# POOL makes the exact 1/std and the shift from chunk 1 on, and the opening runs in another order

**Profiler page.** The page is one execution under the profiler, slowest core; times in us unless marked ns, Lnnn a source line. Parts: engine busy times, 40 slices in busy tenths (PEclk is TensorE's granted clock), DMA queues, the critical chain, the costliest instruction groups (busy, mean ns, idle before and its releaser), DMA issues.

```text
span 113.7 us, 3234 instructions
## 1 busy us (share of the span) xinstructions
PE 104.9 (92%) x1304; PEld 94.5 (83%) x1304; DVE 91.3 (80%) x207; ACT 66.1 (58%) x140; POOL 56.5 (50%) x59
## 2 busy tenths in 40 slices
PE   6960999799999999999999999999999999999990
PEld 6940977579878797969698999999998999999980
DVE  0749973979999999999783341999999999997961
ACT  5162560449595959595982252244499699998000
POOL 8959199905344352617097404000046719999300
PEclk9999656999999999999999999999999999999999
DMA  2899700599499979800000000000000001666795
GB/s 85 248 357 175 197 5 12 135 355 324 69 152 153 164 94 136 133 6 0 0 0 0 6 0 6 6 6 0 6 6 6 3 0 49 215 213 219 265 334 186
DMA packets 29053, 12.30 MB, mean 108 GB/s; under 512 B 19270, under 2 KB 29040, under 8 KB 29040
## 3 DMA queue, kind: packets, MB, share of 16 engines
q1 hardware_dynamic: 29040, 12.11, 44.6%
HBM read 7.78 MB, written 4.33 MB: 106 GB/s over the span
## 4 chain that ended last, share of the span: by engine, by line
PE 87%; DMA 4%; DVE 4%; ACT 1%; SPq 1%; issue 0%
PE y_ps L753 10%; PE xT_ps L753 10%; PE pT_ps L666 8%; PE pT_ps L658 8%; PE pT_ps L659 7%; PE o_ps L682 7%; PE o_ps L683 7%; PE xT_ps L648 5%; DMA W<-in_L_attn_W_dram 4%; PE pT_ps L766 2%; PE xT_ps L700 2%; DVE xn L497 2%; PE pT_ps L774 2%; PE pT_ps L768 2%; PE xT_ps L766 2%; PE o_ps L766 2%
## 5 line engine op out<-in xcount | busy, mean ns | idle before, releaser
L280 POOL TENSOR_TENSOR x<-x,ffn 128x512 f32<-128x512 f32 x16 | 20.3, 1295 | 26.7 <-ACT ffn L334 26.7
L286 POOL TENSOR_TENSOR lo<-p,hi 128x512 fp32r<-128x512 f32 x14 | 18.0, 1300 | 18.4 <-ACT hi L410 18.4
L488 DVE STREAM_TRANSPOSE p<-pT_ps 128x512 f32<-128x512 f32 x16 | 16.6, 1110 | 5.2 <-PE pT_ps L666 5.2
L305 ACT ACTIVATE xn<-x,shift,rstd 128x256 f32<-128x256 f32 x26 | 13.7, 591 | 7.8 <-DVE shift L475 7.8
L584 DVE STREAM_TRANSPOSE p<-T 128x512 f32<-128x512 f32 x16 | 16.9, 1089 | 0.0
L682 PE MATMUL o_ps<-wT,hi 128*128 128x256 f32 x64 | 16.2, 291 | 0.0
L683 PE MATMUL o_ps<-wT,lo 128*128 128x256 f32 x64 | 15.5, 281 | 0.0
L658 PE MATMUL pT_ps<-hi,W1h 128*128 128x512 f32 x32 | 13.8, 433 | 0.7 <-ACT hi L327 0.7
L440 DVE BATCH_NORM_STATS2 stats<-x 128x6 f32<-128x256 f32 x32 | 11.3, 411 | 3.5 <-DMA x<-n_L_attn_input_data_dram 3.5
L659 PE MATMUL pT_ps<-hi,W1l 128*128 128x512 f32 x32 | 13.6, 425 | 0.0
L327 ACT ACTIVATE hi<-xT_ps 128x512 fp32r<-128x512 f32 x16 | 9.3, 588 | 6.2 <-PE xT_ps L700 6.2
(11 more groups left out here) (97 smaller groups left out, 215.2 us busy)
## 6 DMA issues: line engine op xcount, KB each, us to landing
out_dram<-x SPq DMA_DIRECT2D x15, 256.0 KB, 2.2
x<-n_L_attn_input_data_dram SPq DMA_DIRECT2D x7, 512.0 KB, 6.3
T<-padded_taps SPq DMA_DIRECT2D x8, 256.0 KB
x<-n_L_attn_input_data_dram SPq DMA_DIRECT2D x2, 256.0 KB, 2.8
W<-in_L_attn_W_dram SPq DMA_DIRECT2D x2, 256.0 KB, 4.8
ffn<-in_L_ffn_weight_dram SPq DMA_DIRECT2D x1, 256.0 KB, 5.8
out_dram<-x SPq DMA_DIRECT2D x2, 128.0 KB, 2.0
T<-padded_taps SPq DMA_DIRECT2D x4, 56.0 KB
```

The costliest lines, as they stand in the source:

```text
L280: nc.gpsimd.tensor_tensor(at, at, ffn[u][:, :].rearrange("p (t c) -> p t c", t=2), ALU.add).then_inc(ffn_added[u], 1)
L286: nc.gpsimd.tensor_tensor(ylo[h][k % PAIRS][:, :], yT[h][:, k * N:(k + 1) * N], yhi[h][k % PAIRS][:, :].bitcast(f32), ALU.subtract).then_i ...
L305: return nc.scalar.activation(xn[j][:, t, :], x[:, k * CH + t, :], ACT.Identity, bias=shift[j][:, t:t + 1], scale=rstd[j][:, t:t + 1])
L488: V.transpose(dst.rearrange("p r b n -> p (b n) r"), pT_ps[h][:, :].rearrange("p (n i) -> p n i", i=L)[:, :, ::-1]).then_inc(p_done[h], 1)
```

**Timings so far.**

| | before |
|---|---|
| median of 3 runs | 116.28 us (115.55 to 116.89) |
| the profiled execution | 115.59 us |
| its span, first to last instruction | 113.7 us |
| busy PE / DVE / ACT / POOL | 104.9 / 91.3 / 66.1 / 56.5 us |
| share of TensorE in the chain that ended last | 87% |
| share of DVE in that chain | 4% |
| mean granted TensorE clock | 0.970 |
| normalisation of two tiles by DVE, chunk 2 | 0.73 us |
| five clears of T by POOL, from 19.17 us | 3.47 us |

**Task.**

```python
xn = _layernorm(x, axis=-1)                       # (x - mean) / sqrt(var + 1e-5)
p = jnp.matmul(xn, W1) + bias1
p = _fsmn_memory(p, memory_weights)               # per channel: 40 taps over time, plus memory_weights[0] * the rest
attn = jnp.matmul(p, W2) + bias2
delta = 0.7 * jnp.mean(jnp.abs(w))
w_ternary = jnp.where(w > delta, 1.0, jnp.where(w < -delta, -1.0, 0.0))
ffn = jnp.einsum('bsd,od->bso', xn, w_ternary * alpha) + bias
out = x + attn + ffn
```

**Change tried.** Five things are moved.

- From chunk 1 on, POOL instead of DVE computes 1/std (one Newton step) and the shift, in seven small instructions per chunk. Its list has them for chunk k+3 behind the two additions of chunk k's feed-forward.
- The low part of W1 and the ternary weights go from POOL to DVE; the ternary weights are made by two instructions instead of three.
- POOL's clears 7 to 10 of T wait for DVE's two normalised tiles of chunk 0.
- TensorE's opening: transposes by tile 0, 1, 2, 3; the projection of chunk 0, the transposed ternary weights, the taps, half of feed-forward 0, the transposes of chunk 1, the other half, the projection of chunk 1 whole. ACT's and DVE's lists follow.
- The ternary weights' DMA comes ahead of chunk 1's.

```diff
@@ SyncE
+            sp.dma_start(w, w_in.rearrange("(h p) d -> p h d", p=P)).then_inc(w_loaded, 16)
             load_x(1)
-            sp.dma_start(w, w_in.rearrange("(h p) d -> p h d", p=P)).then_inc(w_loaded, 16)
@@ POOL
+            def newton(k):
+
+                j = k % 2
+                pool.wait_ge(agg_done, turn(k))
+                nc.gpsimd.tensor_scalar(vareps[j][:, :], meanvar[j][:, :, 1], EPS, None, ALU.add).then_inc(moments_done, 1)
+                nc.gpsimd.tensor_scalar(negmean[j][:, :], meanvar[j][:, :, 0], -1.0, None, ALU.mult).then_inc(moments_done, 1)
+                pool.wait_ge(rinv_done, turn(k))
+                nc.gpsimd.tensor_tensor(square[j][:, :], rinv[j][:, :], rinv[j][:, :], ALU.mult).then_inc(square_done, 1)
+                pool.wait_ge(moments_done, 2 * k)
+                pool.wait_ge(square_done, k)
+                nc.gpsimd.tensor_tensor(newt[j][:, :], vareps[j][:, :], square[j][:, :], ALU.mult).then_inc(product_done, 1)
+                pool.wait_ge(product_done, k)
+                nc.gpsimd.tensor_scalar(newt2[j][:, :], newt[j][:, :], -0.5, 1.5, ALU.mult, ALU.add).then_inc(factor_done, 1)
+                pool.wait_ge(factor_done, k)
+                nc.gpsimd.tensor_tensor(rstd[j][:, :], newt2[j][:, :], rinv[j][:, :], ALU.mult).then_inc(rstd_by_pool, 1)
+                pool.wait_ge(rstd_by_pool, k)
+                nc.gpsimd.tensor_tensor(shift[j][:, :], negmean[j][:, :], rstd[j][:, :], ALU.mult).then_inc(shift_by_pool, 1)
+
             clear_T(range(0, 7))
-            pool.wait_ge(W1h_done, 1)
-            nc.gpsimd.tensor_tensor(W1l[:, :, :], W1[:, :, :], W1h[:, :, :].bitcast(f32),
-                                    ALU.subtract).then_inc(W1l_done, 1)
+            pool.wait_ge(xn_first[1], 2)
             clear_T(range(7, 11))
-
-            pool.wait_ge(delta_done, 2)
-            nc.gpsimd.tensor_scalar(wneg, w, delta[:, 1:2], None, ALU.is_lt).then_inc(wneg_done, 1)
-            nc.gpsimd.tensor_scalar(tern, w, delta[:, 0:1], None, ALU.is_gt).then_inc(wneg_done, 1)
-            pool.wait_ge(wneg_done, 2)
-            nc.gpsimd.tensor_tensor(tern, tern, wneg, ALU.subtract).then_inc(tern_done, 1)
+            newton(1)
...
+            newton(2)
             clear_T(range(11, G // GS))
             for k in range(CHUNKS):
                 for u in range(2):
                     add_ffn(k, u)
+                if k + 3 < CHUNKS:
+                    newton(k + 3)
@@ ACT
             def normalise(k, j):
-                act.wait_ge(shift_done, turn(k))
+                act.wait_ge(shift_by_pool, k)
...
             root(turn(1), 1)
+            act.wait_ge(wT_mm, 1)
+            nc.scalar.activation(wT[:, :, :], y_ps[1][:, :].rearrange("p (h o) -> p h o", h=KH),
+                                 ACT.Copy).then_inc(wT_done, 1)
+            normalise_first(1, 1)
...
-            normalise_first(1, 1)
+            act.wait_ge(small_loaded, 16 * 3)
+            take_ffn(0, [0])
             x_high(1)
+            take_ffn(0, [1])
             root(turn(2), 0)
-            act.wait_ge(wT_mm, 1)
-            nc.scalar.activation(wT[:, :, :], y_ps[1][:, :].rearrange("p (h o) -> p h o", h=KH),
-                                 ACT.Copy).then_inc(wT_done, 1)
             normalise_first(2, 0)
-            act.wait_ge(small_loaded, 16 * 3)
-            take_ffn(0)
@@ DVE
             normalise_rest(0, 0)
...
-            statistics(1, 1)
-            x_low(0)
-            invert_fully(1, 1)
+            dve.wait_ge(W1h_done, 1)
+            V.tensor_tensor(W1l[:, :, :], W1[:, :, :], W1h[:, :, :].bitcast(f32), ALU.subtract).then_inc(W1l_done, 1)
+
+            dve.wait_ge(x_loaded[1], 16)
+            tile_statistics(1, 1, range(2))
+            x_low(0, [0])
+            tile_statistics(1, 1, range(2, CH))
+            x_low(0, [1])
+            aggregate(1, 1, range(CH))
+            dve.wait_ge(delta_done, 2)
+            V.tensor_scalar(wneg, w, delta[:, 1:2], None, ALU.is_lt).then_inc(wneg_done, 1)
+            dve.wait_ge(wneg_done, 1)
+            V.scalar_tensor_tensor(tern, w, delta[:, 0:1], wneg, ALU.is_gt, ALU.subtract).then_inc(tern_done, 1)
+            invert(turn(1), 1)
+            to_filter_layout(0, 0)
             normalise_rest(1, 1)
-            to_filter_layout(0, 0)
             to_filter_layout(0, 1)
-            dve.wait_ge(x_loaded[2], 16)
-            tile_statistics(2, 0, range(2))
-            x_low(1)
-            tile_statistics(2, 0, range(2, CH))
-            aggregate(2, 0, range(CH))
-            invert_fully(2, 0)
+            statistics(2, 0)
+            x_low(1, [0])
+            invert(turn(2), 0)
+            x_low(1, [1])
             normalise_rest(2, 0)
 
             def first_phase(k, j, more=2):
...
                 to_filter_layout(k, 1)
-                if more >= 2:
-                    newton_a(turn(k + 2), j)
-                    newton_b(turn(k + 2), j)
-                    newton_c(turn(k + 2), j)
-                    shifts(turn(k + 2), j)
                 if more >= 1:
                     x_low(k + 1)
@@ TensorE
-                for t in (0, 2, 1, 3):
+                for t in range(CH):
...
+            pe.wait_ge(W1h_done, 1)
+            pe.wait_ge(W1l_done, 1)
+
+            project(0)
+            pe.wait_ge(tern_done, 1)
...
             last.then_inc(taps_mm, 1)
-            pe.wait_ge(W1l_done, 1)
-            pe.wait_ge(W1h_done, 1)
-
-            project(0)
+            pe.wait_ge(wT_done, 1)
+            feed_forward(0, [0])
             first_transposes(1, 1)
-            project_high(1)
...
-            project_low(1)
-            pe.wait_ge(wT_done, 1)
-            feed_forward(0)
+            feed_forward(0, [1])
+            project(1)
             first_transposes(2, 0)
             feed_forward(1)
```

More of the change, by code:

```diff
@@ L108, in fsmn_ternary_layer @@
         shift = [sb(f"shift{j}", [P, CH]) for j in range(2)]
+        vareps = [sb(f"vareps{j}", [P, CH]) for j in range(2)]
+        negmean = [sb(f"negmean{j}", [P, CH]) for j in range(2)]
+        square = [sb(f"square{j}", [P, CH]) for j in range(2)]
         ident = sb("ident", [P, P])
@@ L166, in fsmn_ternary_layer @@
         shift_done, xn_done = sem("shift_done"), sem("xn_done")
+        moments_done, square_done = sem("moments_done"), sem("square_done")
+        product_done, factor_done = sem("product_done"), sem("factor_done")
+        rstd_by_pool, shift_by_pool = sem("rstd_by_pool"), sem("shift_by_pool")
         xn_first = [sem(f"xn_first{e}") for e in range(2)]
@@ L308, in normalise_first @@
             def normalise_first(k, j):
-                act.wait_ge(shift_done, turn(k) if k else 1)
+                if k:
+                    act.wait_ge(shift_by_pool, k)
+                else:
+                    act.wait_ge(shift_done, 1)
                 if k >= 2:
@@ L476, in shifts, with x_low @@
                                        ALU.mult, ALU.mult).then_inc(shift_done, 1)
-            def x_low(k):
-                for h in range(KH):
+            def x_low(k, halves=range(KH)):
+                for h in halves:
                     dve.wait_ge(hi_done[h], k + 1)
@@ L491, in normalise_rest @@
             def normalise_rest(k, j):
-                dve.wait_ge(shift_done, turn(k))
+                if k:
+                    dve.wait_ge(shift_by_pool, k)
+                else:
+                    dve.wait_ge(shift_done, 2)
                 if k >= 2:
@@ L707, in _ @@
             mm(y_ps[1][:, 0:1], ones[:, :], wabs[:, :], start=True, stop=True).then_inc(wsum_mm, 1)
+            pe.wait_ge(W1h_done, 1)
+            pe.wait_ge(W1l_done, 1)
+            project(0)
+            pe.wait_ge(tern_done, 1)
+            for d in range(KH):
+                for o in range(KH):
+                    last = nc.tensor.transpose(y_ps[1][:, d * D + o * P:d * D + (o + 1) * P], tern[:, o, d * P:(d + 1) * P], ident[:, :])
+            last.then_inc(wT_mm, 1)
             pe.wait_ge(mw_loaded, 16 * 3)
```

**Forecast.** A 3.03 us TensorE wait in the opening and 5.94 us of TensorE per chunk were taken as bounds; chunk 3 normalised near 31.1 us plus four turns of 6.7 to 6.8 us gave 1.8 us slower, 118.0 us, range 115.0 to 120.6 us.

**Outcome.** Slower: a run takes 3.9% more time than it did.

With the change the kernel takes 120.12 us (median of 4 runs, 120.06 to 120.18), and before 115.91 us (median of 4, 114.89 to 116.89): a ratio of 1.0393, 95% interval 1.0315 to 1.0471. It is slower by about 4.2 us. The span of the profiled execution grew from 113.7 to 118.3 us. The kernel before took 111.96 to 113.15 us in 4 of 19 further runs and 114.22 to 116.69 us in the others; its runs above and its profiled one (115.59 us) lie with the others, and the ratios to it under the experiments go by the four (median 112.9 us), against which the loss is 7.2 us. The kernels that contain the change are compared by their own medians.

What follows compares the result with a forecast made beforehand.

Steps and rivals of the forecast that it cites:

- Direction and mechanism: Chunks 4 to 7: ACT and POOL wait for each other in a circle, 3.4 us lost; whole kernel 1.8 us slower, chance 0.60.
- The length of a turn: Chunks 4 to 7: 5.28 us to the end of POOL's additions plus about 1.5 us for seven instructions, 6.8 us.
- a fixed part of 0.18 us: POOL's small instructions: about 0.18 us each, from its 1.28 us subtraction and 0.73 us addition; seven take 1.26 us.
- handshakes: POOL's seven small instructions: 1.26 us alone, about 1.5 us with the waits between engines, an estimate.
- The start of the ring: Chunk 3's normalisation: ends near 31.1 us, also held by POOL's shift, clears and additions, against 32.3 us before.
- the collision of chunk 0: Opening: DVE normalises two tiles in 2.54 us, against 0.73 us for chunk 2; TensorE's 3.03 us wait shrinks to about 1 us.
- The opening's gain: Opening: projection of chunk 0 starts some 3 us earlier, transposes of chunk 2 about 3 us earlier than before.
- TensorE needs 5.94 us per chunk: From about 29 us on: TensorE has no gap and one chunk's transposes follow the last chunk's at 5.94 us.
- the ring was open before: Kernel before, steady part: no closed circle of waits between ACT and POOL; the change closes it, 0.86 us lost per chunk.
- The sum: Chunk 7's transposes: 31.1 us plus four turns of 6.7 to 6.8 us, 57.9 to 58.3 us instead of 56.13 us.

**Why the kernel became slower, and where the prediction was right and wrong.**

The main cause of the loss: with the change, ACT's normalisation of one chunk waits for POOL's seven small instructions, those stand in POOL's list behind the feed-forward additions of an earlier chunk, and those additions wait for ACT, which hands the feed-forward over only after the normalisation before. ACT and POOL thus turn in a ring of 7.28 us per chunk, against 5.92 to 5.94 us per chunk before, and TensorE, with 23.2 us of work in that stretch, is spread over 29.0 us. Putting the seven instructions ahead of the additions, and nothing else, took the kernel from 120.12 to 113.32 us.

- **Direction and mechanism: right; the size: too small.** The forecast was slower by 1.8 us, 118.0 us, by this ring over chunks 4 to 7; measured were 4.2 us. Besides the order, the length of the ring was tested: with only two of the seven instructions moved ahead, a turn fell from 7.27 to 6.64 us and the kernel to 117.14 us.
- **The length of a turn: the step that failed, by its size.** The forecast took a fixed part of 0.18 us per small POOL instruction, worked out from the durations of two larger ones, and 1.5 us for seven with handshakes, hence a turn of 6.8 us. Measured from the end of the additions to the start of the normalisation they cost 2.01 us, and a turn 7.28 us: each of the dependent ones has a duration of 0.20 us but follows the one before after 0.28 to 0.34 us. Of the 0.5 us too little, 0.2 us are the durations (1.46 instead of 1.26 us for the seven) and 0.3 us the handshakes (0.55 instead of 0.24 us). Four turns of 7.28 instead of about 6.75 us are 2.1 us of the miss. The Trainium skill ("Perfetto Trace Analysis", section "GPSIMD Engine Instruction") advises to time POOL by the spacing of starts and not by the reported span; this trace agrees, 0.20 against 0.28 us.
- **The start of the ring: the second term that failed, by 0.75 us, and for another reason.** The forecast had chunk 3 normalised at 31.1 us, held by POOL's list; it was 31.85 us (29.77 + 2.08), held by DVE's statistics. DVE was late since its two tiles of chunk 2 took 4.76 us beside POOL's five clears. With those clears held back the tiles took 0.74 us, and the kernel still 119.72 us, for then POOL's own list held chunk 3. The forecast saw the collision of chunk 0 go and did not ask where the clears that were left would land.
- **The opening's gain: in part a matter of the clock, and mostly gone at chunk 2.** Chunk 1's transposes began 3.4 us earlier, chunk 2's ended 1.4 us earlier, where 3 us were forecast. About 2.3 us of the 3.4 us, an estimate, are a difference of the clock between the two traces: before, the projection of chunk 0 ran at a granted clock of 0.50, its matmuls 0.43 us apart, and after at 1.00, 0.23 us apart; whether the new order kept the clock up is not shown. None of the gain reached the end, since the ring sets the pace from chunk 4 on. With chunks 3 to 7 given back to DVE and the new opening kept, the kernel took 113.11 us, a ratio of 1.0032 (0.9949 to 1.0115) to the kernel before: the opening was not the loss, and no gain either that these runs show.
- **"TensorE needs 5.94 us per chunk": wrong.** With the seven instructions ahead of the additions the chunks followed each other at 5.59 us without a gap on TensorE. The 5.92 to 5.94 us of the kernel before were thus not TensorE's own pace, and the claim that the ring was open before is doubtful: it seems to have been closed already in another way (last section).
- **The sum.** Forecast for chunk 7's transposes was 31.1 + 4 x 6.75 = 58.1 us; measured 31.85 + 4 x 7.28 = 60.97 us, and they began at 61.02 us. The difference of 2.9 us is the start (0.75 us) and the turns (2.1 us). From there to the end of the span took 57.3 us (118.3 - 61.02), and before 57.6 us (113.7 - 56.13). The 1.8 us of the forecast is the lower end of its own sum (57.9 to 58.3 us against 56.13 us).

**What to carry to other kernels.**

When small work moves to an idle engine, follow the engine's list around a full circle: what stands ahead of it there, what that waits for, and whether that in the end waits for this same work one round earlier. Here TensorE's work stayed the same, POOL was busy for only 52% of the span, and the order of two entries in its list was worth 6.8 us. Price a chain of tiny dependent instructions by the spacing of their starts, and look for what a shifted block of work will now run beside.

**What the runs showed of the hardware that was not expected.**

DVE's scaling of f32 tiles and POOL's clears did not share time, one stood still: two tiles took 0.73 us alone, 4.76 us when five clears of 3.45 us started 0.1 us ahead of them, and 0.74 us when the clears were held. The Trainium skill ("SBUF — State Buffer", section "Who interferes with whom") states that DVE in a two-port mode and POOL exclude each other for whole instructions. The trace fits: TensorE's rows show the first tile ready at 24.31 us, just after the clears ended at 24.11 us, and the second at 25.57 us, soon after the first of the two additions was done (24.07 + 1.29 = 25.36 us). It also shows more than one instruction of delay: the first tile stood through all five clears. In three further kernels with the same order of clears and tiles the two tiles took 4.76, 2.95 and 2.96 us, so the price varies: where it was 2.95 us, TensorE had the first tile at 22.83 us, while the clears ran until 24.27 us.

The same may have set the pace of the kernel before. DVE's first Newton instruction, which reads two SBUF operands, took 0.16 us at 24.36 us with POOL idle, and in the opening 0.94 us beside POOL's subtraction for W1's low part, ending with it. In the steady part before it ran like this (timeline before, DVE, POOL and ACT):

```profile
40.88 0.59 DVE L460 SCALAR_TENSOR_TENSOR newt<-rinv 128x4 f32<-128x4 f32 x1
...
38.89 2.56 POOL L280 TENSOR_TENSOR x<-x,ffn 128x512 f32<-128x512 f32 x2 [3.38 <-ACT ffn L334]
...
36.16 2.08 ACT L305 ACTIVATE xn<-x,shift,rstd 128x256 f32<-128x256 f32 x4 [1.36 <-DVE shift L475]
42.10 2.08 ACT L305 ACTIVATE xn<-x,shift,rstd 128x256 f32<-128x256 f32 x4 [1.38 <-DVE shift L475]
```

The Newton step ended at 41.47 us, as POOL's additions ended at 41.45 us; the kernel with chunks 3 to 7 back on DVE shows the same pairs, at 33.26 and 33.24 us. In each of the four turns of either kernel the two ends lie within 0.03 us. The Trainium skill ("SBUF — State Buffer", the same section) states that a DVE instruction with two SBUF inputs contends with a POOL instruction that reads SBUF. Most of the trace agrees, with one exception: at 14.80 us the same instruction and the two behind it took 0.16 us each while POOL's comparison of the ternary weights, from 13.81 to 15.39 us by its row, was running. If it holds for the additions, normalisation, additions, a held Newton step and the next normalisation were already a ring of about 5.94 us: 5.29 us from the start of a normalisation at 36.16 us to the end of the additions at 41.45 us, and 0.65 us to the next start at 42.10 us. The change lengthened it to 7.28 us, and the other order in POOL's list opened it, at 5.59 us. This is read from coinciding ends in two kernels and was not tested by itself. A rival is DVE's own list, whose rows stand nearly back to back in that stretch (22.62 of 23.76 us busy); but without a hold of about 0.43 us (0.59 less 0.16) its turn would be about 5.5 us (5.94 less 0.43), an estimate, so it would not set 5.94 us alone.

TensorE's clock showed in the time of one kernel and not of the other. In the trace before the granted clock fell to 0.50 between 12 and 13 us, after TensorE had stood still from 8.49 to 11.52 us, and rose again between 19 and 20 us, with TensorE at work without a gap since 11.52 us. Over its 19 further runs the kernel before took 115.67 to 116.69 us at a mean clock of 0.955, 114.91 to 115.66 us at 0.969 to 0.970 and 111.96 to 114.22 us at 0.983 to 0.985. With the change the four runs, at 0.971 to 0.986, all lie between 120.06 and 120.18 us. That fits a kernel whose pace a ring of ACT and POOL sets, since TensorE then has time to spare; no run tested this.
